# Routed experts: the down-weight split moves from GpSimd to ScalarE and VectorE, and GpSimd gathers from an index table loaded once

### Which function is being tuned?

```python
E, K, H, I, CAP, SCALE = 32, 6, 512, 256, 192, 1.5
eid = topk_idx.reshape(-1)
pos = cumsum(one_hot(eid, E))[..., eid] - 1              # place of the token in its expert
xb = zeros((E, CAP + 1, H)).at[eid, pos].set(repeat(h, K, axis=0))
g = einsum('ech,eih->eci', xb, w_gate)
u = einsum('ech,eih->eci', xb, w_up)
yb = einsum('eci,ehi->ech', silu(g) * u, w_down)
routed = (yb[eid, pos] * w_slot[:, None]).reshape(-1, K, H).sum(axis=1)
out = x + attention(xn) * silu(routed + shared(xn))
```

### Which lines change?

- One DMA at the end of the attention block loads the slot indices of all 32 experts into a table of 96 x 64; the per-expert index loads and their waits are gone. Slot s of an expert is now row s // 2, half s % 2.
- GpSimd's program in the expert block is unrolled and holds the gathers alone. The small operation (`turn`) ahead of each gather is gone.
- ScalarE makes the high part of the down weights of expert e behind the gu split of e + 2, VectorE the low part behind its own.
- The store of an expert's rows follows the new slot order: two adjacent rows for each partition.

```diff
@@ -736,10 +736,7 @@
                 for g, r in groups[NG:]:
                     load(j, g, r)
 
-            for e in range(2):
-                for h in range(2):
-                    sp.dma_start(keep["index"][:, e, h:h + 1], d["slot_token"][e * CAP + h * HALF:e * CAP + (h + 1) * HALF, :])\
-                      .then_inc(index_loaded, 16)
+            sp.dma_start(keep["index"].rearrange("p (e h) -> p e h", h=2), d["slot_token"].rearrange("(e p h) o -> p e (h o)", e=E, h=2)).then_inc(index_loaded, 16)
             sp.wait_ge(q_split, 16 * KV + 4)
             sp.wait_ge(k_split, 4 * KV + 4)
             for e in range(2):
@@ -798,11 +795,11 @@
                         values(r)
 
             pool.wait_ge(v_split, 4 * KV + 4)
-            pool.wait_ge(index_loaded, 64)
+            pool.wait_ge(index_loaded, 16)
             for e in range(2):
                 for h in range(2):
                     pool.indirect_dma_start(token_rows[:, e, h, :], None, d["xn"],
-                                            bass.IndirectOffsetOnAxis(ap=keep["index"][:, e, h:h + 1], axis=0),
+                                            bass.IndirectOffsetOnAxis(ap=keep["index"][:, 2 * e + h:2 * e + h + 1], axis=0),
                                             bounds_check=T - 1, oob_is_err=False).then_inc(rows_gathered, 16)
             pool.wait_ge(rows_gathered, 64)
 
@@ -1018,7 +1015,7 @@
 
         o_raw = keep["pair_raw"][:, :, :].rearrange("p b (h n) -> p b h n", h=HEADS)
         shared, x = (keep["rows_raw"][:, :].rearrange("p (a b c) -> p a b c", a=2, b=2)[:, a, :, :] for a in range(2))
-        tick, dn_raw = sb("tick", [1, 1]), sb("dn_raw", [P, 2, NI, C])
+        dn_raw = sb("dn_raw", [P, 2, NI, C])
         gu_hi, gu_lo = sb("gu_hi", [P, 2, NC, 2 * I], F32R), sb("gu_lo", [P, 2, NC, 2 * I], F32R)
         dn_hi, dn_lo = sb("dn_hi", [P, 2, NI, C], F32R), sb("dn_lo", [P, 2, NI, C], F32R)
         et_hi, et_lo = sb("et_hi", [P, 2, 2, 2 * CAP], F32R), sb("et_lo", [P, 2, 2, 2 * CAP], F32R)
@@ -1028,18 +1025,16 @@
         wo_raw = sb("wo_raw", [P, 1, C])
         wo_hi, wo_lo = keep["wo_hi"], keep["wo_lo"]
         ident = keep["cst"][0:HALF, C_ID:C_ID + HALF]
-        ones = keep["cst"][:, C_ONES:C_ONES + P]
         p_x, p_gu, p_y = ps("p_x", [P, 2, 512]), ps("p_gu", [P, 2, 2, 512]), ps("p_y", [P, 2, 512])
 
-        index_loaded, gathered, gu_loaded, dn_loaded, stored = (
-            both(n) for n in ("index_loaded", "gathered", "gu_loaded", "dn_loaded", "stored"))
+        gathered, gu_loaded, dn_loaded, stored = (both(n) for n in ("gathered", "gu_loaded", "dn_loaded", "stored"))
         wo_loaded, wo_hi_ready, wo_ready = sem("wo_loaded"), sem("wo_hi_ready"), sem("wo_ready")
         gu_hi_ready, gu_ready = sem("gu_hi_ready"), sem("gu_ready")
         dn_hi_ready, dn_ready = sem("dn_hi_ready"), sem("dn_ready")
         x_psum, et_hi_ready, et_ready = sem("x_psum"), sem("et_hi_ready"), sem("et_ready")
         gu_done, silu_ready, inner_ready, in_hi_ready, in_ready = (
             sem(n) for n in ("gu_done", "esilu_ready", "inner_ready", "in_hi_ready", "in_ready"))
-        y_done, y_evicted, turned = sem("y_done"), sem("y_evicted"), sem("turned")
+        y_done, y_evicted = sem("y_done"), sem("y_evicted")
         ahead_loaded = sem("ahead_loaded")
         block = ctx.enter_context(nc.Block())
         PAIRS = E // 2 - 2
@@ -1050,10 +1045,6 @@
         @block.sync
         def _(sp):
             def load(e, b):
-                sp.wait_ge(x_psum, e + 1)
-                for h in range(2):
-                    sp.dma_start(index[:, b, h:h + 1], d["slot_token"][bass.ds(e * CAP + h * HALF, HALF), :])\
-                      .then_inc(index_loaded[b], 16)
                 sp.wait_ge(gu_ready, e + 1)
                 sp.dma_start(gu_raw[:, b, :, :], ins["wgu"][bass.ds(e, 1)].rearrange("e p c n -> p (e c) n")).then_inc(gu_loaded[b], 16)
                 load_down(e, b)
@@ -1063,7 +1054,6 @@
                 sp.dma_start(dn_raw[:, b, :, :], ins["wdn"][bass.ds(e, 1)].rearrange("e p c n -> p (e c) n")).then_inc(dn_loaded[b], 16)
             for b in range(2):
                 sp.sem_inc(gu_loaded[b], 16)
-                sp.sem_inc(index_loaded[b], 32)
                 load_down(b, b)
             sp.dma_start(wo_raw[:, :, :], ins["wo"][:, HEADS - 1:HEADS, :]).then_inc(wo_loaded, 16)
             with sp.Fori(0, E // 2 - 1) as i:
@@ -1085,32 +1075,12 @@
 
         @block.gpsimd
         def _(pool):
-            def gather(e, b):
-                pool.wait_ge(x_psum, e + 1)
-                pool.wait_ge(index_loaded[b], 16 * (e - b) + 32)
-                turn(nc, tick, ones, turned, e)
+            for e in range(2, E):
+                pool.wait_ge(x_psum, e - 1 + CR)
                 for h in range(2):
-                    pool.indirect_dma_start(rows[:, b, h, :], None, d["xn"],
-                                            bass.IndirectOffsetOnAxis(ap=index[:, b, h:h + 1], axis=0),
-                                            bounds_check=T - 1, oob_is_err=False).then_inc(gathered[b], 16)
-
-            def split_down(e, b):
-                pool.wait_ge(dn_loaded[b], 8 * (e - b) + 16)
-                pool.wait_ge(y_done, e + 1)
-                blocks = lambda m: m.rearrange("p a (u v) -> p (a u) v", v=P)
-                nc.gpsimd.tensor_tensor(blocks(dn_hi[:, b, :, :]), blocks(dn_raw[:, b, :, :]),
-                                        ones.unsqueeze(1).to_broadcast([P, NI * C // P, P]), ALU.mult).then_inc(dn_hi_ready, 1)
-                pool.wait_ge(dn_hi_ready, e + 1)
-                nc.gpsimd.tensor_tensor(dn_lo[:, b, :, :], dn_raw[:, b, :, :], dn_hi[:, b, :, :].bitcast(F32),
-                                        ALU.subtract).then_inc(dn_ready, 1)
-            pool.sem_inc(dn_ready, CR)
-            pool.sem_inc(turned, 3)
-            with pool.Fori(0, E // 2 - 1) as i:
-                for b in range(2):
-                    split_down(2 * i + b, b)
-                    gather(2 * i + b + 2, b)
-            split_down(E - 2, 0)
-            split_down(E - 1, 1)
+                    pool.indirect_dma_start(rows[:, e % 2, h, :], None, d["xn"],
+                                            bass.IndirectOffsetOnAxis(ap=index[:, 2 * e + h:2 * e + h + 1], axis=0),
+                                            bounds_check=T - 1, oob_is_err=False).then_inc(gathered[e % 2], 16)
 
 
 
@@ -1136,8 +1106,13 @@
 
             def store(e, b):
                 act.wait_ge(y_evicted, e + 1 + 1)
-                act.dma_start(d["expert"].rearrange("(e h p) c -> e p h c", h=2, p=HALF)[bass.ds(e, 1)]
+                act.dma_start(d["expert"].rearrange("(e p h) c -> e p h c", h=2, p=HALF)[bass.ds(e, 1)]
                               .rearrange("e p h c -> p (e h) c"), rows_out[:, b, :, :]).then_inc(stored[b], 16)
+
+            def down_weights(e, b):
+                act.wait_ge(dn_loaded[b], 8 * (e - b) + 16)
+                act.wait_ge(y_done, e + 1)
+                nc.scalar.activation(dn_hi[:, b, :, :], dn_raw[:, b, :, :], ACT.Copy).then_inc(dn_hi_ready, 1)
 
             def project_weights(h, count):
                 act.wait_ge(wo_loaded, 16 * count)
@@ -1151,6 +1126,7 @@
                     tokens(e + 1, 1 - b)
                 if weights_ahead:
                     weights(e + 2, b)
+                down_weights(e, b)
                 evict(e - 1, 1 - b)
                 store(e - 1, 1 - b)
             weights(0, 0)
@@ -1159,6 +1135,7 @@
             gate(0, 0)
             tokens(1, 1)
             weights(2, 0)
+            down_weights(0, 0)
             project_weights(HEADS - 1, 1)
             with act.Fori(0, PAIRS) as i:
                 step(2 * i + 1, 1, True, True)
@@ -1195,17 +1172,24 @@
                 dve.wait_ge(in_hi_ready, e + 1)
                 v.tensor_tensor(flat(in_lo), inner[:, b, :], flat(in_hi).bitcast(F32), ALU.subtract).then_inc(in_ready, 1)
 
+            def down_weights(e, b):
+                dve.wait_ge(dn_hi_ready, e + 1)
+                v.tensor_tensor(dn_lo[:, b, :, :], dn_raw[:, b, :, :], dn_hi[:, b, :, :].bitcast(F32), ALU.subtract)\
+                 .then_inc(dn_ready, 1)
+
             def project_weights(h, count):
                 dve.wait_ge(wo_hi_ready, count)
                 v.tensor_tensor(wo_lo[:, bass.ds(h, 1), :], wo_raw[:, :, :],
                                 wo_hi[:, bass.ds(h, 1), :].bitcast(F32), ALU.subtract).then_inc(wo_ready, 1)
             dve.sem_inc(gu_ready, CR)
+            dve.sem_inc(dn_ready, CR)
             def step(e, b, weights_ahead, tokens_ahead):
                 if tokens_ahead:
                     tokens(e + 1, 1 - b)
                 gate(e, b)
                 if weights_ahead:
                     weights(e + 2, b)
+                down_weights(e, b)
             weights(0, 0)
             tokens(0, 0)
             weights(1, 1)
@@ -1448,7 +1432,7 @@
         project(nc, ins, d, keep)
         nc.disable_value_cache = True
```

(2 more changed lines are left out.)

### Where does the old version spend its time?

How to read it: one execution, slowest core, us unless ns; L and a number is a source line. 1 busy time by engine, 2 the same in 40 slices (tenths; PEclk the granted TensorE clock), 3 DMA queues, 4 the chain that set the end, 5 groups by cost and what they waited for, 6 DMA issues and landing times. The chain is left out here.

```text
span 2123.6 us, 36700 instructions
## 1 busy us (share of the span) xinstructions
PE 1955.3 (92%) x10850; PEld 1596.2 (75%) x10850; DVE 1521.5 (72%) x2540; ACT 1094.3 (52%) x2350; POOL 785.8 (37%) x569
## 2 busy tenths in 40 slices
PE   4999999879999999999999999999988889879998
PEld 3678778657877777788777887888777778766776
DVE  6777876357778777777777777777766667756665
ACT  2345453246666566666666666666643434431111
POOL 1057801062110521005201033111057888868652
PEclk9999999989999999999999999999989999998999
DMA  5233332231211111211112111112147677768985
GB/s 211 84 124 119 104 109 80 80 109 41 80 59 38 52 51 57 69 46 51 52 46 80 41 56 50 47 33 88 41 160 235 222 244 231 240 187 259 286 249 170
DMA packets 152421, 243.11 MB, mean 114 GB/s; under 512 B 31186, under 2 KB 72274, under 8 KB 147796
## 3 DMA queue, kind: packets, MB, share of 16 engines
q1 hardware_dynamic: 102688, 157.15, 23.5%
q10 hardware_dynamic: 34740, 46.38, 6.9%
q0 software_dynamic: 14848, 37.81, 6.0%
HBM read 173.96 MB, written 67.31 MB: 114 GB/s over the span
## 5 line engine op out<-in xcount | busy, mean ns | idle before, releaser
L838 ACT ACTIVATE pt_hi<-p_tr 128x512 fp32r<-128x512 f32 (+3 forms) x640 | 342.3, 535 | 314.4 <-PE p_tr L979 310.7
L908 DVE TENSOR_TENSOR pt_lo<-p_tr,pt_hi 128x512 fp32r<-128x512 f32 (+3 forms) x640 | 390.5, 610 | 154.8 <-ACT pt_hi L838 149.3
L824 ACT ACTIVATE prob<-p_s,neg_max 128x512 f32<-128x512 f32 (+3 forms) x640 | 397.7, 622 | 66.0 <-DVE neg_max L901 27.7
L896 DVE TENSOR_REDUCE chunk_max<-p_s 128x1 f32<-128x512 f32 (+2 forms) x576 | 358.1, 622 | 67.0 <-PE p_s L959 58.5
L979 PE MATMUL p_tr<-cst,prob 128*128 128x128 f32 x2176 | 344.7, 274 | 7.1 <-issue 6.8
L753 POOL TENSOR_TENSOR q_hi<-pair_raw,cst 128x512 fp32r<-128x512 f32 x64 | 82.4, 1288 | 676.6 <-PE p_s L959 600.9
L979 PEld LDWEIGHTS p_tr<-cst,prob 128*128 128x128 f32 x2176 | 268.5, 141 | 67.2 <-issue 7.5
L73 PE MATMUL p_o<-pt_hi,v_hi 128*128 128x512 f32 (+3 forms) x640 | 284.3, 444 | 30.6 <-DVE head_out L926 26.5
L954 PE MATMUL p_s<-k_hi,q_hi 128*128 128x512 f32 (+3 forms) x640 | 238.4, 372 | 17.6 <-POOL k_lo L756 13.9
L958 PE MATMUL p_s<-k_lo,q_hi 128*128 128x512 f32 (+3 forms) x640 | 252.5, 395 | 0.0
L959 PE MATMUL p_s<-k_hi,q_lo 128*128 128x512 f32 (+3 forms) x640 | 235.2, 367 | 0.0
(11 more groups left out here) (204 smaller groups left out, 4159.0 us busy)
## 6 DMA issues: line engine op xcount, KB each, us to landing
pair_raw<-in_wgu SPq DMA_DIRECT2D x32, 1024.0 KB, 7.4
qk_heads<-t SPq DMA_DIRECT2D x80, 256.0 KB, 2.6
pair_raw<-qk_heads SPq DMA_DIRECT2D x80, 256.0 KB, 3.3
inv_cols<-inverse_sums ACTq DMA_DIRECT2D x64, 256.0 KB, 3.3
o_heads<-head_out ACTq DMA_DIRECT2D x64, 256.0 KB, 2.5
dn_raw<-in_wdn SPq DMA_DIRECT2D x32, 512.0 KB, 3.7
pair_raw<-o_heads SPq DMA_DIRECT2D x16, 1024.0 KB, 11.4
expert_rows<-rows_out ACTq DMA_DIRECT2D x32, 384.0 KB, 6.3
```

Source lines behind the costliest of these rows:

```text
L824: nc.scalar.activation(prob[:, m % HU, 0:w], p_s[:, m % SRING, 0:w], ACT.Exp, bias=neg_max[:, row % NRING:row % NRING + 1], accum_out=chun ...
L838: nc.scalar.activation(pt_hi[:, m % PRING, x:TG], p_t[:, m % TRING, x:TG], ACT.Copy)\
L896: v.tensor_reduce(chunk_max[:, row % NRING, c:c + 1], s, AX.X, ALU.max).then_inc(max_chain, 1)
L908: v.tensor_tensor(pt_lo[:, m % PRING, x:TG], p_t[:, m % TRING, x:TG], pt_hi[:, m % PRING, x:TG].bitcast(F32), ALU.subtract).then_inc(pt_re ...
```

### How fast was the old version?

| | |
|---|---|
| median of 3 runs | 2127.99 us (2126.35 to 2152.75) |
| span of the profiled execution | 2123.6 us |
| busy, share of the span | PE 92%, PEld 75%, DVE 72%, ACT 52%, POOL 37% |
| expert block | about 1553 to 1905 us |
| 1700 to 1800 us | PE 89.43, DVE 70.74, ACT 40.43, POOL 84.80 us busy; granted clock 0.93; DMA share 0.75, 241 GB/s |

### What was expected?

The prediction took a ring of waits through SyncE's in-order queue as the bound: 13.4 us a turn against 10.75 us, 29 turns adding 77 us, taken as 72 us in all. It forecast 2200 us, range 2160 to 2232 us.

### What happened to the run time?

Slower: a run takes 5.0% more time than it did.

The changed kernel takes 2239.91 us (2233.0 to 2240.76), the one before 2128.07 us in the same comparison. The ratio is 1.0497, with a 95% interval from 1.0461 to 1.0533: slower by 112 us. The span of its profiled execution is 2237.7 us.

The account below looks back on a forecast made before the run.

Parts of the forecast that it names:

- the side that was forecast: Whole kernel: slower by over 2%, chance 0.77, against 0.15 for within 2% and 0.08 for faster by over 2%.
- this ring: Expert stage: dn_lo, SyncE's loads, gu_hi and gu_lo wait in a circle; 29 turns add 77 us.
- off the ring's path: Expert stage: slots loaded at once, fewer store packets and no tick were said not to lie on the ring.
- The predicted turn: One turn of the ring through SyncE's queue: 13.4 us against 10.75 us for one expert before.
- issues of dn_raw, and of wo_raw every second time: SyncE's part of a ring turn: about 0.8 us for these issues.
- issue of gate and up weights until gu_hi starts: Load part of a ring turn: 7.0 us until the 1024 KB land, 7.5 us before.
- waking SyncE, gu_hi, gu_lo, dn_lo: Remaining terms of a ring turn: 0.2 us, 1.9 us, 2.3 us and 1.15 us.
- the first experts have their loads in hand: Start of the expert stage: the reason for taking 72 us in all instead of the ring's 77 us.
- The gain that was forecast and drowned: TensorE in the expert stage: freed gathers remove 36.7 us of waits, but the ring's added time swallows this.
- its reason: VectorE in the expert stage: gu_lo takes 2.29 us where GpSimd is quiet.
- that side: Strongest way to the other side: loads land in some 4 us, ring turns in 10.4 us, kernel about 2090 us.
- Its clock will dip more often: TensorE in the expert stage: more frequent dips of its clock with the ring closed; no size given.

### Why the time came out above the predicted range, on the side that was forecast

**Main cause.** The down split, moved to ScalarE and VectorE behind the gate and up split, closes a ring of waits through SyncE's in-order queue. dn_lo of expert e-2 ends; SyncE, which stood waiting for it, issues dn_raw of e and only then the gate and up weights of e+1; these land; ScalarE makes gu_hi, VectorE gu_lo and then dn_lo of e-1; and so on. Issuing the same gate and up weights ahead of that wait, with no operation changed, took the kernel from 2239.91 us (ratio 1.0497) to 2131.42 us (1.0015). Putting the down split ahead of the gate and up split gave 2096.24 us in one run. Cutting the ring at either place undoes the loss; the work moved to ScalarE and VectorE does not cause it. The prediction had this ring, and the side it forecast was right by it.

**Which part of the change.** The down split moved alone gave a ratio of 1.0602, the index table, unrolled gathers and stores alone 0.992. One after the other they make 1.052, the change's 1.0497 within the intervals. The prediction put the loading of the indices at once off the ring's path. But the index loads of the kernel before, if they are kept, stand in the ring. With them, on a turn without wo_raw, 1.80 us instead of 0.62 us pass from the issue of dn_raw to that of the gate and up weights, and a turn takes 14.9 us instead of 14.16 us.

**The predicted turn was too short.** The prediction was 2200 us, with a range of 2160 to 2232 us, from 29 turns of the ring of 13.4 us each. The step that failed is the size of that turn: it measured 14.16 us. Two of its terms were too small:

| term, us | predicted | measured |
|---|---|---|
| issues of dn_raw, and of wo_raw every second time | 0.8 | 1.06 |
| issue of gate and up weights until gu_hi starts | 7.0 | 7.54 |
| waking SyncE, gu_hi, gu_lo, dn_lo | 5.55 | 5.56 |

The profile before already had both. There the gate and up weights landed after 7.5 us; the prediction took 7.0 us and gave no reason. And the next issue behind wo_raw stood 1.49 us after dn_raw (1705.52 to 1707.01 us), which with some 0.6 us on the other turns makes 1.05 us. With these the sum is 14.1 us. Two slips are small: the terms as given add up to 13.35 us, and half the distance from 1686.58 to 1708.18 us is 10.80 us, not the 10.75 us that stood for one expert before.

Why these weights take 7.54 us on the mean until gu_hi starts (the median until they land is 7.3 us) is open. There was less traffic on the average than before (173 GB/s against 224), but each load starts 0.6 to 1.6 us behind another 512 KB, every second time with 256 KB of wo_raw between. On turns with wo_raw gu_hi started 8.3 us after the issue, on the others 6.9 us. That wo_raw is the reason is not shown: with it issued behind the gate and up weights, 7.9 us on the mean passed on both kinds of turns, and with the down split moved alone 6.9 us on turns with wo_raw and 7.4 us on the others. The Trainium skill (DMA: Bandwidth & Descriptors, "Issuing engines are not separate DMA queues") says that DMAs of all issuing engines share the same 16 DMA engines and interleave. The trace agrees as far as it goes: of the turns without wo_raw, the five in which GpSimd issued its first gather within 1 us of the weights took 7.5 us, the nine in which it came 2.2 us or more behind them 6.5 us. No run holds the gathers apart from the loads.

The profiled executions differ by 114 us, where the prediction had 72 us. In 29 turns the ring added 29 x (14.16 - 10.68) = 101 us and not 77. The prediction took 5 us off because the first experts have their loads in hand; in the trace the block grew by 104.5 us from its first dn_raw to the first matmul of the combination (357.8 to 462.3 us), so its ends added 3.6 us. The rest lies outside the block, 5.3 us before it and 4.3 us behind it. That can be scatter: in the profiled executions of all kernels here the block begins between 1545.86 and 1558.68 us, and 210.8 to 218.8 us follow behind it. The median left the range by 8 us; the 24 us by which the ring's share was too small are three times that.

**The gain that was forecast and drowned.** The gather waits of 36.7 us did vanish. gu_lo took 2292 ns, as the prediction had it, but its reason was wrong. It read the 2.29 us at 1709.93 us as a time when GpSimd is quiet, while GpSimd began dn_hi at 1710.44 us, inside it. The last section tells what decides. Both gains became worth something only when the ring was open: 2096.24 us in one run with the down split first, and, with wo_raw loaded ahead too, 8.78 us an expert at a granted clock of 1.00 and 2070.77 us in all. The prediction priced that side at 2090 us, but by a route that did not occur, loads that land in 4 us.

**The clock.** "Its clock will dip more often" holds, and the granted clock of the expert block was lower the less TensorE was busy in it: 0.92 before (busy 304.58 of 358 us), 0.83 with the ring (341.78 of 463 us), 0.97 with both loads ahead (287.00 of 303 us). The clock does not set the turn. All 29 turns of the changed kernel took 5.55 to 5.57 us from the start of gu_hi to the next issue of dn_raw, gu_hi started each time when its load landed, and none of the terms is a matmul.

**What was missed.** wo_raw, behind the same wait, is a second path: ScalarE in its program order waits for it before the silu and et_hi of the next expert. With the gate and up weights alone ahead, it held the kernel at 2131 us instead of 2071 us. While the first ring was closed, moving wo_raw out changed nothing (2235.59 us, 1.0491 against 1.0497).

### What carries over to other kernels?

When an operation moves to another engine, write down behind what it now stands in that engine's program and who waits for its result, then follow the waits until they end or come back. If they come back through a queue that issues loads in order, the time of one turn is the sum of the terms, whatever each engine's busy share. Take each term from a measured row: an error in it counts once for every turn. In a queue that waits in order, put every load whose buffer is free ahead of the wait for a buffer that comes free late. A long wait beside a closed ring may be worth nothing; it gets its price only once the ring is open.

### What did the runs show of the hardware?

VectorE's gu_lo, the same 128x2048 subtraction in SBUF, took 3920 ns on the mean in the kernel before (1560 to 1900 us), where GpSimd splits the down weights, between 2283 and 4896 ns. With GpSimd left to its gathers it took 2282 to 2294 ns, 32 times. So the work that GpSimd took off VectorE, 1.22 us of dn_lo per expert, cost VectorE 1.6 us in gu_lo alone: VectorE's busy time in the block fell from 240.56 to 198.12 us although it took over dn_lo. With the split back on GpSimd gu_lo took 4321 ns again. The Trainium skill (GPSIMD Engine Reference, "Specifications") says that GpSimd shares its SBUF interfaces with VectorE and that they contend when a VectorE instruction has two SBUF inputs, which gu_lo has. The trace agrees.

The trace also shows how: the two take turns and do not slow each other in part. Here, in the kernel before, gu_lo ends 2.15 us after dn_hi ends, about the time of a whole gu_lo, and dn_lo ends 2.21 us after gu_lo:

```profile
1698.66 4.47 DVE L1180 TENSOR_TENSOR gu_lo<-pair_raw,gu_hi 128x2048 fp32r<-128x2048 f32 x1
```

```profile
1698.40 2.58 POOL L1101 TENSOR_TENSOR dn_hi<-dn_raw,cst 128x1024 fp32r<-128x1024 f32 x1
1701.07 4.27 POOL L1104 TENSOR_TENSOR dn_lo<-dn_raw,dn_hi 128x1024 fp32r<-128x1024 f32 x1
```

In the kernel before and the one with the split back on GpSimd, all 51 gu_lo that took over 3 us ended 2.14 to 2.17 us behind the end of a split of GpSimd. The 13 that took 2.28 or 2.29 us had none to wait for, and where GpSimd began one inside them, it was GpSimd's that stretched, to end 2.21 to 2.26 us behind gu_lo. GpSimd's issuing of gathers did not slow gu_lo measurably: in the changed kernel it ran beside nine of the 32.
